# Windowed attention of a four-layer network: another order of the matmuls of neighbouring tiles, second buffers, another order on ScalarE

### Which function is being tuned?

```python
q, k, v = heads(depthwise_conv3x3(gn(x), qkv_w) + qkv_b)
k_win = k[:, R, Cc]            # 8 x 8 window, dilation 2, stride 2
v_win = v[:, R, Cc]
logits = einsum('bijnd,bipjqnd->bijnpq', q * scale, k_win)
attn = softmax(logits over the 64 keys)
out = einsum('bijnpq,bipjqnd->bijnd', attn, v_win)
out = einsum('bchw,oc->bohw', out, proj_w) + proj_b
x = x + out
x = x + layer1(gn(x)); x = x + layer2(gn(x)); x = x + layer3(gn(x))
```

### What does the change do?

- TensorE: slot n transposes the exponentials of tile n, then projects tile n-3 and transposes the output of tile n-2 (all full-width), then makes the scores of tile n+2 and weighs the values of tile n-1 (both half-width). Before, the order was: exponentials n, scores n+2, output n-1, weighing n, projection n-1.
- `PT`, `On` and `OT` get a second buffer each, in space of `vB` that is free by then.
- ScalarE: slot n copies the first half of `PT` of tile n, adds the bias to the projection of tile n-3, copies the second half, makes the exponential of tile n+1, then copies the transposed output of tile n-2.
- VectorE normalises tile n-3 between the row maximum and the subtraction of tile n.
- GpSimd adds tile n-3 in slot n; the loops run one or two slots longer.

```diff
--- before.py
+++ after.py
@@ -246,13 +246,14 @@
         vS = [carve2(4 * ROWV)[0:2 * SUB].rearrange("p (j h d) -> p j h d", j=4, h=HEADS) for _ in range(KV)]
 
         kpart = [[Ksp[i][:, j] for j in range(3)] for i in range(2)]
-        PT = carve(HEADS * 128)
+        vBf = vB.rearrange("p i n -> p (i n)")
+        PT = [carve(HEADS * 128), vBf[:, 0:HEADS * 128]]
         VT = [carve(2 * ROWV).rearrange("p (e h d) -> p e h d", e=2, h=HEADS) for _ in range(VBUFS)]
-        On = carve(128)
+        On = [carve(128), vBf[:, HEADS * 128:HEADS * 128 + 128]]
         tapf = carve2(HB * W)
         tapped = tapf.rearrange("p (a w) -> p a w", w=W)
         kf = [x.rearrange("p (a b) -> p a b", b=SUB) for x in (tapf[:, 0:VB], tapf[:, VB:2 * VB])]
-        OT = carve(128)
+        OT = [carve(128), vBf[:, HEADS * 128 + 128:HEADS * 128 + 256]]
         Pj = [carve(128) for _ in range(PJBUFS)]
         smax = [carve(HEADS) for _ in range(2)]
         srec = carve(HEADS)
@@ -683,9 +684,9 @@
                                         ALU.add).then_inc(S["l0_x"], 1)
             for k in range(FIRST_TAPS):
                 late_tap(k)
-            for n in range(TILES0 + 2):
-                if there(n - 2):
-                    add_attention(n - 2)
+            for n in range(TILES0 + 3):
+                if there(n - 3):
+                    add_attention(n - 3)
                 if there(n):
                     prepare(n)
 
@@ -973,29 +974,36 @@
                 nc.scalar.activation(Pj[n % PJBUFS], ps[:, 6 + n % 2, 128:256], ACT.Identity, bias=pjb
                                      ).then_inc(S["pj_ev"], 1)
 
+            def turned(n):
+
+                act.wait_ge(S["ot_ps"], n + 1)
+                if n >= 2:
+                    act.wait_ge(S["pj_ps"], n - 1)
+                nc.scalar.activation(OT[n % 2].rearrange("p (a e b) -> p e a b", e=2, b=8),
+                                     ps[:, 6 + n % 2, 0:128].rearrange("p (e a b) -> p e a b", e=2, b=8),
+                                     ACT.Copy).then_inc(S["ot_ev"], 1)
+
             def slot(n):
-                if there(n - 2):
-                    projected(n - 2)
-                if there(n):
-                    for j in range(2):
+                for j in range(2):
+                    if there(n):
 
                         act.wait_ge(S["pt_ps"], 2 * n + j + 1)
-                        nc.scalar.activation(PT[0:KEYS, 512 * j:512 * j + 512], ps[0:KEYS, 4 + j, 0:512],
+                        if n >= 2:
+                            act.wait_ge(S["o_ready"], n - 1)
+                        nc.scalar.activation(PT[n % 2][0:KEYS, 512 * j:512 * j + 512], ps[0:KEYS, 4 + j, 0:512],
                                              ACT.Copy).then_inc(S["pt_ev"], 1)
-                if there(n - 1):
-
-                    act.wait_ge(S["ot_ps"], n)
-                    nc.scalar.activation(OT.rearrange("p (a e b) -> p e a b", e=2, b=8),
-                                         ps[:, 6 + (n - 1) % 2, 0:128].rearrange("p (e a b) -> p e a b", e=2, b=8),
-                                         ACT.Copy).then_inc(S["ot_ev"], 1)
+                    if j == 0 and there(n - 3):
+                        projected(n - 3)
                 if there(n + 1):
                     exponentials(n + 1)
+                if there(n - 2):
+                    turned(n - 2)
                 tr, tc = divmod(n, TC)
                 if tc in (1, 3) and tr < TR - 2:
                     query_round(tr + 2, (tc - 1) // 2)
 
             exponentials(0)
-            for n in range(TILES0 + 2):
+            for n in range(TILES0 + 3):
                 slot(n)
             gn_root(1)
             gn_apply(1, rows[:, :, 4:4 + W], FIRST_ROWS)
@@ -1262,13 +1270,14 @@
 
                 pe.wait_ge(S[f"vt_in{n % VBUFS}"], 16 * sum(value_loads(m) for m in range(n % VBUFS, n + 1, VBUFS)))
                 if n >= 2:
+                    pe.wait_ge(S["o_norm"], n - 1)
                     pe.wait_ge(S["pj_ev"], n - 1)
                 for h in range(HEADS):
                     if h % 4 == 0:
                         pe.wait_ge(S["pt_ev"], n * 2 + h // 4 + 1)
                     for e in range(2):
                         i = mm(ps[64 * e:64 * e + 64, 6 + n % 2, 256 + VW * h:256 + VW * h + VW],
-                               PT[0:KEYS, 128 * h + 64 * e:128 * h + 64 * e + 64],
+                               PT[n % 2][0:KEYS, 128 * h + 64 * e:128 * h + 64 * e + 64],
                                VT[n % VBUFS][0:KEYS, 0 if n % TC == TC - 1 else e, h],
                                start=True, stop=True)
                 i.then_inc(S["o_ready"], 1)
@@ -1287,18 +1296,20 @@
                     keep_warm(4, WARM[n])
                 if there(n):
                     attend(n)
+                if there(n - 3):
+                    pe.wait_ge(S["ot_ev"], n - 2)
+                    mm(ps[:, 6 + (n - 3) % 2, 128:256], sqT[:, 0, :], OT[(n - 3) % 2], start=True, stop=True
+                       ).then_inc(S["pj_ps"], 1)
+                if there(n - 2):
+                    pe.wait_ge(S["o_norm"], n - 1)
+                    if n >= 4:
+                        pe.wait_ge(S["ot_ev"], n - 3)
+                    nc.tensor.transpose(ps[:, 6 + (n - 2) % 2, 0:128], On[(n - 2) % 2], ident
+                                        ).then_inc(S["ot_ps"], 1)
                 if there(n + 2):
                     scores(n + 2)
                 if there(n - 1):
-
-                    pe.wait_ge(S["o_norm"], n)
-                    nc.tensor.transpose(ps[:, 6 + (n - 1) % 2, 0:128], On, ident).then_inc(S["ot_ps"], 1)
-                if there(n):
-                    weigh(n)
-                if there(n - 1):
-                    pe.wait_ge(S["ot_ev"], n)
-                    mm(ps[:, 6 + (n - 1) % 2, 128:256], sqT[:, 0, :], OT, start=True, stop=True
-                       ).then_inc(S["pj_ps"], 1)
+                    weigh(n - 1)
 
 
             pe.wait_ge(S["k_in"], 16 * 6 * 6)
@@ -1307,7 +1318,7 @@
             scores(1)
 
             pe.wait_ge(S["vt_ev"], 6)
-            for n in range(TILES0 + 1):
+            for n in range(TILES0 + 3):
                 slot(n)
             gn_mean(1)
 
@@ -1601,6 +1612,8 @@
                 v.wait_ge(S["s_ready"], n + 1)
                 V.tensor_reduce(smax[par], sc, AX.X, ALU.max)
                 v.drain()
+                if there(n - 3):
+                    normalise(n - 3)
                 if n >= 2:
 
                     v.wait_ge(S["pt_ps"], 2 * (n - 1))
@@ -1613,7 +1626,9 @@
                 v.wait_ge(S["o_ready"], n + 1)
                 V.reciprocal(srec.unsqueeze(2), O[:, :, HD:HD + 1])
                 v.drain()
-                V.tensor_tensor(On.rearrange("p (h d) -> p h d", h=HEADS), O[:, :, 0:HD],
+                if n >= 2:
+                    v.wait_ge(S["ot_ps"], n - 1)
+                V.tensor_tensor(On[n % 2].rearrange("p (h d) -> p h d", h=HEADS), O[:, :, 0:HD],
                                 srec.unsqueeze(2).broadcast_to([C, HEADS, HD]), ALU.mult).then_inc(S["o_norm"], 1)
 
 
@@ -1624,14 +1639,13 @@
                 V.bn_stats(stats[:, k, :], Xr[:, 8 * tr:8 * tr + 8, 48 * part:48 * part + 48])
 
             def slot(n):
-                if there(n + 1):
-                    masked_less_max(n + 1)
-                if there(n - 1):
-                    normalise(n - 1)
-                if there(n - 4) and (n - 4) % STAT_TILES == STAT_TILES - 1:
-                    tile_stats((n - 4) // STAT_TILES)
-            masked_less_max(0)
-            for n in range(TILES0 + 2):
+                if there(n):
+                    masked_less_max(n)
+                elif there(n - 3):
+                    normalise(n - 3)
+                if there(n - 6) and (n - 6) % STAT_TILES == STAT_TILES - 1:
+                    tile_stats((n - 6) // STAT_TILES)
+            for n in range(TILES0 + 3):
                 slot(n)
             v.drain()
```

### Where does the old version spend its time?

How to read it: one execution, slowest core, us unless ns; L and a number is a source line. 1 busy time by engine, 2 the same in 40 slices (tenths; PEclk the granted TensorE clock), 3 DMA queues, 4 the chain that set the end, 5 groups by cost and what they waited for, 6 DMA issues and landing times.

```text
span 1253.4 us, 36400 instructions; the slowest of 8 cores (1240.9 to 1253.4 us)
## 1 busy us (share of the span) xinstructions
PE 1115.4 (89%) x15964; PEld 971.4 (77%) x15964; DVE 778.5 (62%) x1233; ACT 456.8 (36%) x923; POOL 468.1 (37%) x485
## 2 busy tenths in 40 slices
PE   0885999999979999999999997999669999999997
PEld 0653888888868888888888885555469999999996
DVE  7854788888761111112333335655579999999996
ACT  1444788888773000001100001000145555556542
POOL 2446685232114200001000001545256777777751
PEclk9897999999889999999999998999889999999998
DMA  9489677878723000000000000000000000000000
GB/s 244 104 168 209 128 147 152 169 147 154 136 72 127 3 3 2 3 3 3 2 3 3 3 2 2 1 1 1 0 1 1 1 2 1 7 1 2 8 1 7
DMA packets 60709, 63.27 MB, mean 50 GB/s; under 512 B 15527, under 2 KB 56337, under 8 KB 60039
## 3 DMA queue, kind: packets, MB, share of 16 engines
q1 hardware_dynamic: 53015, 56.57, 20.9%
q10 hardware_dynamic: 7040, 3.02, 1.2%
q0 software_dynamic: 496, 1.35, 0.5%
HBM read 50.24 MB, written 10.69 MB: 49 GB/s over the span
## 4 chain that ended last, share of the span: by engine, by line
PE 79%; DVE 8%; issue 5%; DMA 3%; SPq 1%; ACT 1%; DVEq 1%; POOL 1%; ACTq 0%; POOLq 0%
PE ps L1333 26%; PE ps L1452 15%; PE ps L1369 8%; PE ps L1437 6%; PE ps L1270 5%; PE ps L1257 5%; DVE pad L1651 4%; PE ps L1185 3%; PE ps L1245 3%; PE ps L1300 2%; DMA XG<-in_x 1%; PE ps L1295 1%; PE ps L1466 1%; PE ps L1402 1%; DMA work<-kparts 1%
## 5 line engine op out<-in xcount | busy, mean ns | idle before, releaser
L1333 PE MATMUL ps<-pad,w1T 128*64 128x96 f32 x6840 | 326.8, 249 | 34.0 <-DVE pad L1651 34.0
L1333 PEld LDWEIGHTS ps<-pad,w1T 128*64 128x64 f32 x6840 | 291.1, 137 | 68.8 <-DVE pad L1651 67.0
L1452 PE MATMUL ps<-Fwin,pad 128*128 128x176 f32 x1296 | 220.1, 316 | 9.0 <-issue 6.5
L1651 DVE SCALAR_TENSOR_TENSOR pad<-ps,pad 128x96 f32<-128x96 f32 x190 | 49.0, 258 | 284.0 <-PE ps L1333 284.0
L1452 PEld LDWEIGHTS ps<-Fwin,pad 128*128 128x128 f32 x1296 | 196.1, 192 | 11.1 <-issue 8.1
L813 POOL TENSOR_TENSOR pad<-pad 128x768 f32<-128x768 f32 x108 | 160.3, 1485 | 87.2 <-PE ps L1437 66.2
L1090 ACT ACTIVATE pad<-ps 128x384 f32<-128x384 f32 x216 | 94.4, 489 | 89.4 <-PE ps L1437 89.1
L729 POOL TENSOR_TENSOR work<-pad 128x392 f32<-128x392 f32 (+1 forms) x52 | 49.2, 976 | 195.4 <-DVE pad L1537 195.4
L845 ACT ACTIVATE tiny<-tiny 128x1 f32<-128x1 f32 x4 | 0.8, 203 | 300.9 <-DVE tiny L1528 300.9
L1602 DVE TENSOR_REDUCE pad<-ps 128x8 f32<-128x968 f32 x72 | 83.6, 1161 | 40.0 <-PE ps L1245 40.0
L1437 PE MATMUL ps<-cst,pad 128*128 128x128 f32 x693 | 98.0, 277 | 6.3 <-DVE pad L1835 4.4
(11 more groups left out here) (228 smaller groups left out, 1635.3 us busy)
## 6 DMA issues: line engine op xcount, KB each, us to landing
pad<-qparts SPq DMA_DIRECT2D x72, 192.0 KB, 5.2
pad<-values SPq DMA_DIRECT2D x132, 64.3 KB
XG<-in_x SPq DMA_DIRECT2D x4, 1152.0 KB, 12.0
qparts<-work SPq DMA_DIRECT2D x12, 384.0 KB, 6.3
XG<-in_x SPq DMA_DIRECT2D x12, 384.0 KB, 4.1
work<-in_L_conv_feat_s SPq DMA_DIRECT2D x1, 4096.0 KB
work<-kparts SPq DMA_DIRECT2D x36, 96.0 KB, 6.4
qparts<-work SPq DMA_DIRECT2D x12, 192.0 KB, 4.3
```

Of the source, the lines that this page charges most:

```text
L1333: m = mm(ps[o, bank, 0:W], w1T[:, t, o], rows[:, src, t:t + W], start=False, stop=(t == 8))
L1452: i = mm(ps[:, 3 * (c % 2) + j // 2, 256 * (j % 2):256 * (j % 2) + WINS * CPG], PTS[(2 * c + j // 3) % 4][0:WK, 128 * (j % 3):128 * (j % 3 ...
L1651: V.scalar_tensor_tensor(out=rw, in0=ps[:, bank, 0:W].unsqueeze(1), scalar=0.0, in1=rw, op0=ALU.max, op1=ALU.add).then_inc(S["row_new"], 1)
```

### How long did it take before?

| | |
|---|---|
| time, median of 3 runs | 1253.75 us (1244.46 to 1254.86) |
| profiled execution, its own time | 1255.27 us |
| its span (core 3, the slowest; cores 1240.9 to 1253.4) | 1253.4 us |
| attention tiles, about | 118 to 366 us of the span |
| busy in 200 to 250 us: PE, DVE, ACT, POOL | 50.00, 44.08, 42.66, 18.40 us |
| busy in 250 to 300 us: PE, DVE, ACT, POOL | 49.78, 43.85, 43.17, 16.46 us |
| granted TensorE clock in 150 to 300 us | 1.00 |

### Did it help?

Change in run time: +0.71%.

| | before | after |
|---|---|---|
| time, median of 10 runs | 1248.07 us | 1258.07 us |
| ratio, with its 95% interval | | 1.0071 (1.0044 to 1.0098) |
| profiled execution, its own time | 1255.27 us | 1257.18 us |
| spans of its cores | 1240.9 to 1253.4 us | 1244.1 to 1255.3 us |
| attention, from its first scores (L1245; L1253) to L1325 (L1336) of layer 1, mean of 8 cores | 252.0 us | 256.6 us |

The account below looks back on a forecast made before the run. The prediction took ScalarE's longer loop with TensorE in attention as the bound: +0.16 us on about 68 tiles, 10.9 us, plus 0.6 us tail, less about 2.5 us of instruction gaps, +9 us: 1263 us, range 1253 to 1272.

Parts of the forecast that it names:

- the sum: Attention stage: 10.9 us for ScalarE's longer loop, plus 0.6 us tail, less about 2.5 us instruction gaps: +9 us.
- the tail: End of the attention tiles: the change makes it longer, by 0.6 us.
- second buffers: Second buffers in the attention stage remove waits that are not last in the loop of TensorE and ScalarE.
- ScalarE's loop: Transposes, projection, its bias, second copy, exponential: 3.40 us a tile, +0.16 us on about 68 tiles, 10.9 us.
- TensorE's gain: Attention tiles: less work on TensorE, the lone transpose near 0.13 us instead of 0.26; own period near 3.0 to 3.1 us.
- The 2.5 us of instruction gaps: TensorE in attention: its new idle time absorbs about 2.5 us of its instruction gaps, taken off the added time.
- The strongest way to the other side: Projection reaches ScalarE early enough to be hidden; TensorE's 3.08 us rules, 0.16 us less on 68 tiles: 1243 us.

### Why the prediction's time was right and its main reason wrong

The prediction said 1263 us, 9 us more than before, since ScalarE's new order would lengthen the loop that binds it to TensorE from 3.24 to 3.40 us a tile. The change did cost about 9 us (ratio 1.0071, 1.0044 to 1.0098); the 1258 us measured lie lower than 1263 mostly since the kernel before took 1248 us in the median of ten runs, and not 1254 as in three. But the tile got shorter, 3.20 us, and the cost came from a place that the prediction did not look at. Two misses cancelled, and that the difference came out right is luck.

**The main cause is the order in SyncE's queue.** The change weighs tile n one slot later on TensorE. The value loads wait until an earlier tile has been weighed, and the query transfers of the next row of tiles stand behind them in the same queue. So these were issued too late. From the issue of the last write of a row's queries to the landing of its last read it takes 12.8 to 13.0 us, before and after. Before the change TensorE was ready for them 14.5 us after that issue, and after it 12.0 us (means of 10 rows of tiles on 8 cores). TensorE waited for the queries 8.3 us on the mean of the cores (6.9 to 10.9), against 0.6 us before.

With only those transfers (and the reload of the map that stands among them) moved one tile earlier in the queue of the changed kernel, the waits fell to 0.45 us, attention from 256.6 to 249.5 us, and the ratio to the kernel before became 0.9986 (0.9933 to 1.004). With the same transfers moved one tile later in the kernel before, and no other edit, the waits rose to 8.0 us, attention from 252.0 to 263.1 us, and the ratio was 1.0047 (1.0002 to 1.0093). The intervals of the ratios are wide; the median span of a core says the same more sharply: 1242.8 us before, 1249.4 with the change (1249.9 when it was run again), 1241.2 with the queue moved earlier in it, and 1253.6 with the queue moved later in the kernel before. The cause is so shown from both sides.

**The step that failed first: the sum has no term for transfers.** It adds up the loop of the engines and the tail, and puts at nothing the queue of SyncE, whose waits for a weighed tile (`o_ready`) move with the weighing. The runs showed 8.3 us of waits for queries in its place, 7.7 more than before. That second buffers remove no wait that is last in the engines' loop may well stand, but it says nothing of who else waits for the weighing.

**ScalarE's loop: the structure was right, its size wrong.** The loop over transposes, projection, bias, second copy and exponential was forecast at 3.40 us and is 3.20. Its terms were taken from the kernel before, where the transposes stand ahead of half-width work and the projection behind it: 1.03 to the projection (measured 0.97), 0.52 from the projection to its reader (0.42), and 0.01 to 0.02 in each of the four others. That the loop binds was right: with the exponential cut from 1.01 to 0.81 us (two of eight heads left out) the period fell to 3.06. Against the kernel before, the new order so brings 0.04 us a tile, about 3 us on 66 tiles, and does not cost 10.9.

**TensorE's gain was right, and mostly could not be spent.** The prediction put TensorE's own work at 3.0 to 3.1 us a tile instead of 3.24. In the changed kernel it is 3.20 less the 0.17 of waiting, about 3.03 us; 3.06 is reached with the short exponential. From start to next start the projection takes 0.22 where it took 0.32, the lone transpose 0.20 where it took 0.26, and the eight transposes 0.97 where they took 1.03. Two of the four changes between full and half width in a tile fell away. The Trainium skill says in TensorEngine Tiling (Array Packing), section Key Properties, that a change of the tiling mode, not of the tile alone, drains TensorE. The trace agrees, with these 0.06, 0.10 and 0.06 us, about 0.1 us for each change that fell away. That the drain is what took them was not tested apart.

**The tail was undersized.** From the last tile's transposes of the exponentials to its projection it took 3.92 us before and 6.74 after, +2.8 us where 0.6 was forecast. All of it lies ahead of the last weighing, which starts 4.26 us after those transposes where it took 1.44: it now stands one slot later, behind the weighing of the tile before it (which waits 0.61 us for the bias of a projection) and the projections and transposes of older tiles. From the last weighing on it is 2.48 us in both. The 2.5 us of instruction gaps that idle time was to absorb can't be separated in the traces.

**The account** of the two profiled executions, each on its slowest core, for attention: +6.7 us (255.5 to 262.3). Queries +9.2 (10.9 less 1.7), tail +2.8, the 66 tiles of the steady part -2.9, the first five tiles -2.3 (19.5 to 17.2 us). That adds up to +6.8; the stretches at a granted clock of 0.50 behind long waits, which both have, are not in it. The time rose more than attention does on the mean core of these executions (+4.6 us). Part of it can be the one execution that was profiled, as the median core span rose by 6.6 us over the runs and attention by 6.5 us when the change was run again. Part can be that the time is that of the slowest of eight cores, which meets the longest waits and stretches of low clock. How the difference splits was not measured.

**The strongest way to the other side**, TensorE's period of 3.08 us ruling, was a real possibility (3.06 with the short exponential). But its time of 1243 us would hardly have followed: at 3.06 us a tile the queries were late again even with their transfers moved earlier, and TensorE waited 2.7 to 5.6 us for them on the four cores read.

**Moving the projection's bias was no remedy.** With it behind both copies of the transposed exponentials the period was 3.37 us instead of 3.20, since the weighing waits for it (0.28 us a tile).

### What carries over to other kernels?

When an order of work on one engine changes, list everyone who waits for each moved instruction, the DMA queues above all: a transfer behind another's wait inherits that wait, and its deadline may be far from the place of the change. After moving work by a slot, look at whether the queue's entries should move by a slot too. A duration read before an instruction is moved holds for its old neighbours; the same matmul behind others of its own width was 0.06 to 0.10 us shorter here.

### What did the runs show that was not expected?

- Some waits of TensorE for the queries were followed by a stretch at a granted clock of 0.50, in which the transposes of a tile took up to 2.06 us instead of 1.14. In the tiles of the changed kernel there were six such waits, of 1.23 to 2.25 us on cores 0, 1, 3, 5 and 7, with stretches of 3 to 10 us. Others as long, 2.27 us on core 6 and 2.00 us on core 1, were followed by none. Over 140 to 360 us the mean granted clock of the cores was 0.99 there, 0.97 with the queue moved later in the kernel before, and 0.995 in the kernel before.
- A slower tile can hide a late transfer: at 3.37 us a tile the waits for queries were 2.9 us with the late queue, at 3.20 us 8.3 us.
